# Causal attention: the value products of two key tiles side by side, in every second step of the tile loop

## The edit

TensorE's tile loop no longer makes value products in every tile. In tile 1 it makes those of tiles 10 and 11 of the step before, ahead of its scores; in tiles 3, 5, 7, 9 and 11 those of the tiles k - 3 and k - 2. After the last step both of the last tiles are made. ScalarE's copies of the finished halves move to tile 1 and tile 5, ahead of the exponentials of that tile. Nothing is added or dropped.

```diff
@@ TensorE, step @@
                 for k in range(NCT):
-
-                    here = (s, buf, rnd, k - 1) if k > 0 else (s - 1, (buf - 1) % NB, after(buf, rnd, -1)[1], NCT - 1)
-                    late = k > 0 or has_prev
+                    if k == 1 and has_prev:
+                        before = (s - 1, (buf - 1) % NB, after(buf, rnd, -1)[1])
+                        for kk in (NCT - 2, NCT - 1):
+                            value_waits(*before, kk)
+                            values(before[1], kk)
+                    if k % 2 == 1 and k > 2:
+                        for kk in (k - 3, k - 2):
+                            value_waits(s, buf, rnd, kk)
+                            values(buf, kk)
                     for j in range(GH):
                         scores(s, buf, k, j)
                         work(k, j)
-                    if late:
-                        value_waits(*here)
-                        values(here[1], here[3])
@@ TensorE, after the last step @@
-            value_waits(s, s % NB, s // NB, NCT - 1)
-            values(s % NB, NCT - 1)
+            for kk in (NCT - 2, NCT - 1):
+                value_waits(s, s % NB, s // NB, kk)
+                values(s % NB, kk)
@@ ScalarE, step @@
                 for k in range(NCT):
                     ch, kt = TILES[k]
                     lo = first_col(ch, kt)
+                    if k == 1 and has_prev:
+                        take_raw(s - 1, 1)
+                    if k == ENDS[0] + 2:
+                        take_raw(s, 0)
                     wait_from(act, pv_done, s * NCT + k - NP + 1)
...
-                    if k == 0 and has_prev:
-                        take_raw(s - 1, 1)
-                    if k == ENDS[0] + 1:
-                        take_raw(s, 0)
```

## The computation

```python
x = x + _layernorm(_L0_attn_ref(_layernorm(x), ...))      # causal attention, here
x = x + _layernorm(_L0_ffn_ref(_layernorm(x), ...))       # second block

def _L0_attn_ref(x_bld, Wq, Wkv_down, Wk_up, Wv_up, Wout):
    q_blhd = jnp.einsum('bld,dhk->blhk', x_bld, Wq)
    latent_bll = jnp.einsum('bld,dc->blc', x_bld, Wkv_down)
    k_blhd = jnp.einsum('blc,chk->blhk', latent_bll, Wk_up)
    v_blhd = jnp.einsum('blc,chk->blhk', latent_bll, Wv_up)
    attn = jnp.einsum('bqhd,bkhd->bhqk', q_blhd, k_blhd) / jnp.sqrt(jnp.asarray(HD, dtype=x_bld.dtype))
    attn = jax.nn.softmax(jnp.where(mask, attn, neg_inf), axis=-1)
    y_blhd = jnp.einsum('bhqk,bkhd->bqhd', attn, v_blhd)
    return jnp.einsum('bqhd,hdo->bqo', y_blhd, Wout)
```

## Where the time went without the edit

| what | value |
|---|---|
| time, median of 3 (lowest, highest) | 2310.68 us (2307.89, 2313.39) |
| the profiled execution's own time, its span | 2316.17 us, 2314.4 us |
| granted TensorE clock, mean of the span | 0.939 |
| causal attention stage, about | 150 to 890 us |
| busy in 470:670, PE / DVE / ACT / POOL | 193.46 / 170.30 / 106.29 / 155.42 us, clock 1.00 |
| one step of the stage | about 43 us |
| value products of the stage, L759 | 1536 matmuls, 164.9 us busy |
| scores of the stage, L739 | 768 matmuls, 302.9 us busy |
| maxima of the stage, L686 | 768 matmuls, 283.9 us busy |
| exponentials of the stage, L865 (ACT) | 768, 351.8 us busy |

### One profiled run, no edit

One profiled execution on the slowest core, in us unless ns is written; L12 is line 12 of the kernel. 1 busy time (PEld: TensorE's weight loads), 2 busy tenths in 40 slices (PEclk: granted clock), 3 DMA queues, 4 the chain that ended last, 5 costly groups with the idle time before them and its releaser, 6 DMA issues. The chain is left out here.

```text
span 2314.4 us, 35514 instructions
## 1 busy us (share of the span) xinstructions
PE 2049.4 (89%) x12848; PEld 1177.8 (51%) x12848; DVE 1574.2 (68%) x3062; ACT 1249.4 (54%) x2370; POOL 570.2 (25%) x589
## 2 busy tenths in 40 slices
PE   5759999999999984746999999999999699999997
PEld 3335555555555543522333333333333289999997
DVE  3457888888888863756888888888888234444443
ACT  2314555555555551112777777777777546555664
POOL 0005777778778782121000000000000000000000
PEclk9758999999999996865999999999999889999999
DMA  6752222322322103561110011000100100000000
GB/s 190 227 154 61 64 51 65 70 51 58 77 51 52 47 15 125 219 235 47 36 35 24 24 31 39 24 24 27 44 24 1 53 10 15 15 15 15 15 10 14
DMA packets 62826, 136.23 MB, mean 59 GB/s; under 512 B 12825, under 2 KB 30593, under 8 KB 62145
## 3 DMA queue, kind: packets, MB, share of 16 engines
q1 hardware_dynamic: 62656, 134.03, 19.4%
HBM read 78.89 MB, written 54.53 MB: 58 GB/s over the span
## 5 line engine op out<-in xcount | busy, mean ns | idle before, releaser
L1229 DVE TENSOR_REDUCE f_part_max<-f_ps_m 128x2 f32<-128x1024 f32 x512 | 602.3, 1220 | 147.3 <-PE f_ps_m L1117 144.8
L1209 ACT ACTIVATE f_probs<-f_ps_s 128x512 f32<-128x512 f32 x1024 | 529.0, 605 | 182.2 <-PE f_ps_s L1146 182.2
L865 ACT ACTIVATE a_probs<-a_ps_s 128x512 f32<-128x512 f32 (+3 forms) x768 | 351.8, 491 | 357.2 <-PE a_ps_s L741 252.0
L886 DVE TENSOR_REDUCE a_part_max<-a_ps_w 128x1 f32<-128x512 f32 (+3 forms) x768 | 385.3, 550 | 96.5 <-PE a_ps_w L688 74.8
L592 POOL TENSOR_TENSOR a_sums<-a_sums,a_probs 128x512 f32<-128x512 f32 (+3 forms) x384 | 376.4, 1009 | 15.3 <-ACT a_probs L865 13.7
L1146 PE MATMUL f_ps_s<-f_q,f_k 64*128 64x512 f32 x1024 | 353.2, 472 | 10.4 <-ACT f_probs L1209 6.2
L1146 PEld LDWEIGHTS f_ps_s<-f_q,f_k 64*128 64x128 f32 x1024 | 142.0, 185 | 337.1 <-ACT f_probs L1209 257.7
L739 PE MATMUL a_ps_s<-a_many,a_one 97*128 97x512 f32 (+3 forms) x768 | 302.9, 415 | 8.1 <-DMA a_many<-a_rows 3.2
L686 PE MATMUL a_ps_w<-a_one,a_many 96*128 96x512 f32 (+3 forms) x768 | 283.9, 412 | 27.7 <-DMA a_one<-k1h 20.8
L1159 PE MATMUL f_ps_o<-f_probs,f_v 128*32 128x512 f32 x2048 | 273.3, 606 | 0.0
L2046 PE MATMUL e_ps_y<-e_w,e_hid 128*128 128x128 f32 x2048 | 239.4, 275 | 0.0
(11 more groups left out here) (183 smaller groups left out, 2044.8 us busy)
## 6 DMA issues: line engine op xcount, KB each, us to landing
a_many<-q1h SPq DMA_DIRECT2D x32, 512.0 KB, 6.6
q1h<-q_hi SPq DMA_DIRECT2D x16, 512.0 KB, 2.7
q1l<-q_lo SPq DMA_DIRECT2D x16, 512.0 KB, 3.7
a_many<-q1l SPq DMA_DIRECT2D x16, 512.0 KB, 8.6
y<-a_y SPq DMA_DIRECT2D x32, 256.0 KB, 2.0
m_y<-y SPq DMA_DIRECT2D x4, 2048.0 KB, 7.9
v<-m_v_ext SPq DMA_DIRECT2D x4, 2048.0 KB, 8.2
f_v<-v SPq DMA_DIRECT2D x16, 512.0 KB, 3.2
```

Of the source, the lines that this page charges most:

```text
L865: nc.scalar.activation(probs[:, k % NP, j, lo:HALF], ps_s[:, (GH * k + j) % NS, lo:HALF], ACT.Exp, scale=scale).then_inc(exp_done, 1)
L886: dve.reduce_max(part_max[:, i, j, kk:kk + 1], ps_w[:, bank, 0:width], AX.X).then_inc(work_free, 1)
L1209: nc.scalar.activation(probs[:, n % NP, j, :], ps_s[:, m % NS, :], ACT.Exp, scale=scale).then_inc(exp_done, 1)
L1229: dve.reduce_max(part_max[:, h % 2, i, 2 * pair:2 * pair + 2, kk], ps_m[:, place["max", u] % NW, :, :], AX.X).then_inc(max_taken, 1)
```

## On the chip

Slower: a run takes 0.66% more time than it did.

The changed kernel takes 2327.57 us (median of 6), beside 2313.76 us for the kernel before in the same runs: ratio 1.0066, 95% interval 1.0046 to 1.0086. It is slower by 0.66%, clear of the noise though under 2%: 15 us between the means, 14 us between the medians. 2298 us, faster, was predicted.

A forecast was written before the change was run, and what follows sets the result against it. TensorE, busy 193.5 of 200 us in the causal attention stage, was taken as the bound. 2310.7 - 22 (fewer weight changes) + 9 (longer wait for the negated maxima) = 2298 us, range 2284 to 2312, 0.70 for faster.

The forecast's parts named there:

- the longer wait: Before the turned row maxima in tile 8, TensorE's wait for VectorE grows about 0.6 us a step, 9 us in all.
- The price of a change of shape: TensorE switching between 128-column and 32-column weights: 0.23 us per removed change, 6 pairs x 16 steps, 22 us at most.
- The way to slower that was named: Two-group pause, about 2 us, starves ScalarE and VectorE: over 1.6 us a step, 26 us, giving 2323 us; slower 0.14.

## Review

### Why the prediction was wrong

**The measured cause.** The change was slower by 0.66% because it moved one of its six merged groups, the value products of tile 6, from ahead of the turning of the negated maxima to behind it. With that group alone put back, the changed kernel took 2298.35 us instead of 2327.57 us and was 0.66% faster than the kernel before (2315.46 us in the same runs); with that group alone moved in the kernel before, it took 2334.36 us, 1.0% slower. TensorE cannot turn the maxima until VectorE has negated them, and the group of 0.99 us had filled that time. The wait there went from 0.75 us a step to 1.95 us in steps without a disturbance. Timed from one negation to the next, the 15 steps of a profiled execution took 671.1 us in the changed kernel and 642.3 us with that group put back. Of these 28.8 us some 13 are the group's own cost (0.87 us a step, the longer wait above all), 5 the drops of the clock and 11 the held additions that are told below. Only for the last is it not shown that the group's place was the reason; had they come back in full, the estimate from these rows is 2298 + 11 = 2309 us, still not slower than the kernel before.

**The price of a change of shape was about right.** The prediction took 0.23 us for each pair of value groups merged, six pairs a step, 22 us in all. The five other pairs, with tile 6 put back, shortened a plain step from 43.79 to 42.54 us: 1.25 us, or 0.25 us each if all of it is put down to the merging.

**The step that failed first is the longer wait.** The wait of TensorE for the negated maxima was to grow by 0.6 us a step, 9 us in all. It grew by 1.2 us where nothing else disturbed the step. With 1.2 in its place the prediction's own sum gives 2310.7 - 22 + 18 = 2307 us, which is still faster: this step alone does not turn the sign. The group of tile 6 behind the turning, its own merging counted in, cost 0.86 us a step in the kernel before (43.79 to 44.65 us) and 0.87 us in the changed one (42.54 to 43.41 us). Of the 1.25 us gained, 0.38 us a step was left, 5.7 us over 15 steps, where the prediction had 13 us in all.

**What the prediction left out made it slower.** Two costs were put at nothing, without a reason given:
- The clock. TensorE standing nearly 2 us was followed by a stretch of 3.4 us at a granted clock of 0.50 (1.2 GHz) in some steps, at about 1.6 us each. The changed kernel had two right at a negation. A third, of 6.8 us, began 2 us behind a stop of 1.04 us for a bank, 3.2 us ahead of a negation, and the step behind it was 1.6 us longer. The kernel before had none at a negation in 15 steps; the changed kernel without the addition of the next point had nine.
- An addition of VectorE for head 3 of tile 5. It fell 0.60 us into the first of three GpSimd additions, where it had fallen 1.03 us in before and taken 0.8 us. In 8 of 15 steps it was held through all three, 3.7 us instead of 1.2, VectorE's next maxima came late, TensorE waited for them to free a bank (1.03 us in one of these steps), and the step took 45.04 instead of 43.41 us.

The sum over the 15 distances between negations in the two profiled executions is: -5.7 us for the plain steps, 8 x 1.63 = +13.0 us for the held additions, 3 x 1.6 = +4.8 us for the drops of the clock, together +12.1 us, beside 671.1 - 658.9 = +12.2 us measured. (Each of the two kernels has some 2 us besides. Before, 1.8 of them are one drop of the clock at 767 us, behind a stop of 0.79 us; after, 1.3 are in the first step and 0.4 in each of two others.) The rest of the 15 us is the 5 us by which the stage took longer behind the last negation, less 1.6 us by which it was earlier at the first. With tile 6 put back that last stretch took 55.0 us, as before (54.9), and not 60. Its mean granted clock was 0.94 before, 0.86 in the changed kernel and 0.90 with tile 6 put back; that the clock made it longer is not shown.

**With fewer held additions came more drops of the clock.** With the addition moved one maximum earlier, the held ones went from 8 to 3 and the drops at a negation from 2 to 5, and the time stayed at 2328.81 us. With the addition left out there were no held ones and nine drops, at 2323.75 us. A held addition shortened the wait before the turned maxima from 1.95 to 1.48 us in its own step. In the three kernels that keep all six pairs and the addition (in its place, one maximum earlier, one later), ten of the 11 drops at a negation came behind a step in which it was not held. So the addition, which the two traces point to first, was a part of the loss but not what had to be undone.

**The way to slower that was named** was the pause of 2 us among the row maxima starving the other engines. That is not what happened: those pauses are all still in the kernel that took 2298.35 us. That its price, 2323 us, lies near the measured 2327.57 us is chance.

**What stays open** is why the addition is held in one step and not in the next. It started at the same offset into the GpSimd addition within 0.03 us in both, and was held in 8 of 15 steps of the changed kernel and in 1 of 15 with tile 6 put back, at the same offset. That tile 6's place stopped it is therefore not shown. Open too is why the clock falls behind one stop and not behind the next: the same 1.95 us were followed by nine drops in 15 steps in one kernel and by three in another.

### What to carry to other kernels

When work is gathered to save changes of shape, look for what each piece was hiding before it moved: a piece that stood ahead of a wait is worth about its whole length there (0.99 us; moving it away made a step 0.86 us longer, its own merging counted in), against 0.23 us for the merging. Merge where TensorE has no wait coming, and leave the piece ahead of the wait in place; here that one exception turned 0.66% slower into 0.66% faster. And try a part of the change alone before chasing the most striking row of the trace.

### What the runs showed of the hardware

- An addition of VectorE with both inputs in SBUF took the rest of the GpSimd addition under way plus 0.55 us (0.67 + 0.55 = 1.22 us), which fits the two engines taking turns. It could also lose its turn at the next ends: held through two more GpSimd additions, 1.24 us apart, it took 3.70 us. The Trainium skill, "SBUF — State Buffer", section "SBUF: two separate sides", says that a VectorE operation with two SBUF inputs and a GpSimd operation that reads SBUF share a pair of ports by an exclusive lock held for a whole instruction, and that whichever starts first has it. The 1.22 us agree with that. The 3.70 us do not: VectorE's addition had been waiting when GpSimd's two later ones started, and they went ahead of it.
- Stops of TensorE of 1.7 to 1.95 us, once a step in an otherwise busy stage, were followed in some steps by a drop of the granted clock from 1.00 to 0.50 (1.2 GHz) for 3.4 us: in nine of 15 steps of one kernel, in three of 15 of another. A drop cost about 1.6 us. Behind stops of 0.75 us at the same place there was none, in 15 steps of the kernel before. Short stops are not safe for that: at another place a drop of 3.4 us came behind a stop of 0.79 us, once in 15 steps, and in the kernel before without the addition one of 17.1 us came there, in a step that took 51.3 us instead of 43.8.
